# Two steps of a hand-written order moved by one slot: a transpose on TensorE and a rotary product on VectorE

## The chip, the cores and the metric

The kernel runs on one core of a Trainium2 chip. The metric is the device time of one execution in microseconds (us), the median of three runs. The engines are named as the profile names them: PE is TensorE (PEld its weight loads), DVE is VectorE, ACT is ScalarE, POOL is GpSimd, SP is SyncE, which only issues DMAs here.

## The reference

Two layers on x of 16 x 512 x 256 (batch, tokens, width). Each layer normalizes x, and adds an attention branch and a second branch to it. In layer 0 the branches are a grouped attention (16 query heads, 4 key heads of 64, with a bias per head) and a block of a small causal attention (16 heads of 16) followed by a mixture of 8 experts. The part that the change touches belongs to the small attention of layer 0:

```python
def _mha(x, w_qkv, w_o):                 # x: 16 x 512 x 256, H = 16 heads, HD = 16
    q, k, v = jnp.split(x @ w_qkv, 3, axis=-1)
    ...
    q = _rope(q, cos, sin)
    k = _rope(k, cos, sin)
    scores = jnp.einsum('bhqd,bhkd->bhqk', q, k) / jnp.sqrt(jnp.float32(HD))
    scores = jnp.where(causal, scores, -jnp.inf)
    attn = jax.nn.softmax(scores, axis=-1)
    y = jnp.einsum('bhqk,bhkd->bhqd', attn, v)
    ...
```

## The kernel before

Layer 0 runs as a pipeline over the 16 batches. Each batch f has a frame of 128 slots (`FRAME`, slot number r = n % 128), and every engine walks the same slots in its own program. What an engine does in a slot is written out by hand as tests on r; the order of these tests is the order of the engine's instructions. An engine never passes a waiting instruction: what stands behind it waits too. Engines meet only through semaphores.

**Slots 0 to 63** hold the small attention, one unit (one head, one query tile of 128) per slot. Scores are computed twice. `scores(u)` on PE (L648) puts the scores of a unit into a bank, `row_max(u)` on DVE (L961) takes the negated maximum of each row. Four units (four heads) make a quad. `split(q)` on POOL (L1408 to L1414, four small instructions) cuts the four maxima into three bf16 parts, `turn(q)` on PE (L653) transposes them, and `place(q)` on ACT (L1228) copies them under the queries, so that the second, transposed product, `turned_scores(u)` on PE (L665, L666), comes out with the maximum already subtracted. `exponentials(u)` on ACT (L1240) and `values_of(q)` on PE (L680) follow, `turn_out` on DVE (L1032, L1034) after each fourth quad. The second pass runs 11 slots behind the first; its last 11 units are packed two to a slot into slots 64 to 69 (`TAIL`).

**Slots 64 to 127** hold the grouped attention of the same batch: `scores_g(p)` on PE (L699), `biased_max` on DVE (L974), `exponentials_g` on ACT (L1248), `scale` on POOL (L1420), `turn_g` on PE (L710) and `values_g` (L727). `scores_g(f, 0)` waits for all 64 row maxima of the batch (`s.max_ready`), `scores_g(f, 1)` for all 16 placed quads.

**Between them** stand the projections of this and the next batch c = f + 1. `fill_qk(c, j, d)` on PE (L792) makes the query and key rows for the next small attention in one of two banks, and `products(c, k)` on DVE (L1026, L1027) reads such a bank, multiplies by the cosine and the sine, and gives the bank back. They are there for c up to 15, so in the frames of the batches 0 to 14 and in a first frame ahead of them, not in the last. After layer 0 come the experts and layer 1, which the change does not touch.

Of the kernel before, what the change touches and what calls it, by code (L numbers as in the profile page):

```python
# [449 lines left out]
def layer0(nc, a, x1_d, xf_d, gt_d, bias_d, K):  # L450

    ctx = ExitStack()
    with ctx:
# [120 lines left out]
        def there(c):  # L574
            return 0 <= c < B
# [61 lines left out]
        with nc.Block() as block:  # L637
            @block.tensor
            def _(pe):
# [10 lines left out]
                def turn(q):  # L650
                    pe.wait_ge(s.split, 4 * q + 4)
                    wait(pe, s.max_placed, q)
                    nc.tensor.transpose(MAXT[:, 0:P // 2].bitcast(BF16), max_parts[:, q % 2, :], ident_b[:, :]).then_inc(s.max_turned, 1)  # L653
# [192 lines left out]
                for n in range(FIRST, LAST):  # L846
                    f, r = n // FRAME, n % FRAME
                    c = f + 1
                    if there(f):
                        if r < 64:  # L850
                            scores(UNITS * f + r)
                        if r % 4 == 3 and 7 <= r < 64:
                            turn(QUADS * f + (r - 7) // 4)
                        if 11 <= r < 64:
                            turned_scores(UNITS * f + r - 11)
                        for u in TAIL.get(r, ()):
                            turned_scores(UNITS * f + u)
                        if r % 4 == 0 and 16 <= r <= 64:
                            values_of(QUADS * f + (r - 16) // 4)
                        if r == 65:  # L860
                            turn(QUADS * f + 15)
                        if r in (67, 69, 71):
                            values_of(QUADS * f + 13 + (r - 67) // 2)
                        if r in (64, 66):
                            scores_g(f, (r - 64) // 2)
                        if r >= 68 and r % 4 == 0:
                            scores_g(f, (r - 64) // 2)
                            scores_g(f, (r - 64) // 2 + 1)
                        if r >= 70:
                            turn_g(f, (r - 70) // 2, r % 2)  # L870
                        if r >= 75 and r % 8 in (3, 7):
                            values_g(f, (r - 75) // 8, (r - 75) // 4 % 2)
# [65 lines left out]
            def _(dve):  # L938
# [79 lines left out]
                def products(c, k):  # L1018
                    key = ("qk", c, k)
                    a2, e = divmod(k, 2)  # L1020
                    if k == 0 and c > 0:
                        dve.wait_ge(s.placed[1], 64 * c)
                    if k == 2:
                        dve.wait_ge(s.low_done, 4 * c + 2)
                    dve.wait_ge(s.w_ready, W.count(key))
                    nc.vector.tensor_tensor(arena[:, e, :], W.bank(key)[:, :], cos[:, :], ALU.mult)  # L1026
                    nc.vector.tensor_tensor(arena[:, 3 - e, :], W.bank(key)[:, :], sin[:, :], ALU.mult).then_inc(W.emptied(key)[0], 1)  # L1027
# [102 lines left out]
                for n in range(FIRST, LAST):  # L1130
                    f, r = n // FRAME, n % FRAME
                    c = f + 1
                    if there(f):
                        if r < 64:
                            row_max(UNITS * f + r)
                        if r >= 64:
                            biased_max(f, (r - 64) // 2, r % 2)
                        if r >= 67 and r % 2:
                            reciprocal_g(f, (r - 67) // 2)
                        if r >= 71 and r % 2:  # L1140
                            copy_g(f, (r - 71) // 2)
                    if there(f - 1):
                        if r == 1:
                            reciprocal_g(f - 1, 31)
                        if r in (1, 3, 5):
                            copy_g(f - 1, 29 + (r - 1) // 2)
                        if r == 28:
                            add_wo(f - 1, 0)
                        if r == 59:
                            add_wo(f - 1, 1)  # L1150
                        if r in (24, 26, 32, 37, 41, 48):
                            router(f - 1, 1 + (24, 26, 32, 37, 41, 48).index(r))
                        if r == 53:
                            copy_gT(f - 1)
                    if there(f):
                        if r in (3, 6):
                            rope(f, 0, (r - 3) // 3)
                        if r in (8, 11):
                            rope(f, 1, (r - 8) // 3)
                        if r in (14, 16):  # L1160
                            rope(f, 2, (r - 14) // 2)
                        if r in (42, 45):
                            rope(f, 3, (r - 42) // 3)
                        if r in (82, 86):
                            rope(f, 4, (r - 82) // 4)
                        if r in (30, 46, 62):
                            turn_out(f, (r - 30) // 16)
                        if r == 73:
                            turn_out(f, 3)
                        if r in (52, 78):  # L1170
                            turn_back(f, (r - 52) // 26)
                        if r in (94, 102):
                            add_out(f, (r - 94) // 8)
                        if r == 104:
                            dve.wait_ge(s.ssq2, NT * (f + 1))
                            nc.vector.tensor_scalar(mean_sq2[:, :], ssq2[:, :], 1.0 / D, RMS_EPS, ALU.mult, ALU.add).then_inc(s.mean_sq2, 1)
                        if 107 <= r < 111:
                            scale_rms2(f, r - 107)
                        if r == 119:
                            router(f, 0)  # L1180
                    if there(c):
                        if r == 17:
                            dve.wait_ge(s.ssq, NT * (c + 1))
                            nc.vector.tensor_scalar(mean_sq[:, :], ssq[:, :], 1.0 / D, RMS_EPS, ALU.mult, ALU.add).then_inc(s.mean_sq, 1)
                        if 20 <= r < 24:
                            scale_rms(c, r - 20)
                        if r in (34, 39):
                            products(c, (r - 34) // 5)
                        if r in (63, 66):
                            products(c, 2 + (r - 63) // 3)  # L1190
                    if c == 0 and r == 0:
                        for t in range(NT):
                            statistics(0, t)
                        variance(0)
                        for t in range(NT):
                            centre(0, t)
                    if there(c + 1):
                        if 114 <= r < 118:
                            statistics(c + 1, r - 114)
                        if r == 120:  # L1200
                            variance(c + 1)
                        if 123 <= r < 127:
                            centre(c + 1, r - 123)
                    if c == 0:
                        if r == 25:
                            make_bias(0, 6)
                        if r == 40:
                            make_bias(6, 12)
                        if r == 67:
                            make_bias(12, 16)  # L1210

            @block.scalar
            def _(act):
# [120 lines left out]
                for n in range(FIRST, LAST):  # L1334
                    f, r = n // FRAME, n % FRAME
                    c = f + 1
                    if there(f):
                        if r % 4 == 3 and 7 <= r < 64:
                            place(QUADS * f + (r - 7) // 4)
                        if 11 <= r < 64:  # L1340
                            exponentials(UNITS * f + r - 11)
                        for u in TAIL.get(r, ()):
                            exponentials(UNITS * f + u)
                        if r == 65:
                            place(QUADS * f + 15)
                        if r >= 65:
                            exponentials_g(f, (r - 65) // 2, (r - 65) % 2)
                        if r >= 72 and r % 2 == 0:
                            copy_g(f, (r - 72) // 2)
                        if r >= 80 and r % 8 == 0:  # L1350
                            copy_out_g(f, (r - 80) // 8)
# [1029 lines left out]
```

## Time and profile before

| | |
|---|---|
| median of three runs | 4324.55 us (4323.59 to 4331.27) |
| the profiled execution's own time | 4331.27 us |
| its span, first to last instruction | 4329.4 us |
| mean granted TensorE clock | 0.974 of full speed |
| PE busy | 3895.7 us, 90% |
| DVE busy | 3007.5 us, 69% |
| ACT busy | 2581.9 us, 60% |
| POOL busy | 2412.5 us, 56% |

The 16 turns of a last quad, `turn(15)` of each frame, tell where the frames lie: the last `place` of a frame starts at 163.6 us in the first and at 2689.4 us in the last, so that a frame takes some 168.4 us. Busy shares are of the whole span. A timeline row gives the start in us, the length, the engine, the line of the kernel, the operation, what it writes and reads, how many instructions were merged into the row, and in brackets the idle time of the engine before it and what ended it. PEclk is the granted share of TensorE's full clock.

### The profile page before, as it was taken

To read this page: it belongs to the slowest core of one execution; us is meant where nothing else is said; L and a number is where in the kernel's file an instruction comes from. 1 tells how busy PE (TensorE), PEld (TensorE's weight loads), DVE (VectorE), ACT (ScalarE), POOL (GpSimd) and SP (SyncE) were. 2 spreads that over 40 slices of the span, in tenths; PEclk is the share of its full clock that TensorE was granted. 3 is DMA by queue.
4 is the path that set the end of the run, shared out by engine and by line. 5 is a ranking of instruction groups with operands and counts; after the bars stand their busy time and mean duration, and the time that the engine had idled before them with its cause. 6 is when DMAs were issued, how large, how long until landed. Compare 5 with 4: busy or idle time off the path is not lost. (4 is left out here: it accounts for less than half of the span.)

```text
span 4329.4 us, 105712 instructions
## 1 busy us (share of the span) xinstructions
PE 3895.7 (90%) x37596; PEld 2560.4 (59%) x37596; DVE 3007.5 (69%) x8821; ACT 2581.9 (60%) x6209; POOL 2412.5 (56%) x3854
## 2 busy tenths in 40 slices
PE   3999999999999999999999999739599999999998
PEld 1565656556656556656565566526366666666666
DVE  4676776776777767767767676561577778778786
ACT  2656556556566566565565565402377777777776
POOL 3656557566576575565665664525455545555552
PEclk7999999999999999999999999959799999999999
DMA  4323334334243243343342432223422424334231
GB/s 128 72 77 86 80 76 94 74 89 94 59 104 79 70 91 77 75 89 79 84 94 66 97 83 66 69 75 61 66 53 48 69 46 59 61 48 68 46 56 26
DMA packets 168566, 317.06 MB, mean 73 GB/s; under 512 B 21680, under 2 KB 112112, under 8 KB 162928
## 3 DMA queue, kind: packets, MB, share of 16 engines
q1 hardware_dynamic: 162928, 300.88, 32.6%
q0 software_dynamic: 3968, 5.25, 0.7%
q8 instruction: 305, 5.00, 0.5%
q10 hardware_dynamic: 1152, 4.19, 0.3%
q14 instruction: 213, 1.74, 0.2%
HBM read 126.66 MB, written 32.59 MB: 37 GB/s over the span
## 5 line engine op out<-in xcount | busy, mean ns | idle before, releaser
L1420 POOL TENSOR_SCALAR l_prob_wo<-l_prob_wo,l_recip_g 128x384 f32<-128x384 f32 (+3 forms) x768 | 926.8, 1217 | 265.5 <-DVE l_recip_g L980 261.5
L1871 DVE TENSOR_REDUCE l_neg_max<-l_bank 128x1 f32<-128x512 f32 x1024 | 680.2, 684 | 260.6 <-PE l_bank L1710 258.9
L1997 ACT ACTIVATE l_pts<-l_bank 128x512 f32<-128x512 f32 x1024 | 593.0, 596 | 297.3 <-PE l_bank L1725 288.4
L1248 ACT ACTIVATE l_prob_wo<-l_prob_wo,l_neg_max_g 128x128 f32<-128x128 f32 (+3 forms) x1024 | 571.2, 559 | 299.1 <-DVE l_neg_max_g L974 293.2
L961 DVE CUSTOM_DVE_ANT_0 l_bank<-l_bank,l_mask 128x128 f32<-128x128 f32 (+3 forms) x1024 | 500.7, 500 | 318.0 <-PE l_bank L648 309.7
L1240 ACT ACTIVATE l_pts<-l_bank 128x128 f32<-128x128 f32 (+3 forms) x1024 | 437.3, 436 | 424.3 <-PE l_bank L666 407.7
L974 DVE CUSTOM_DVE_ANT_0 l_prob_wo<-l_bank,l_bias 128x128 f32<-128x128 f32 (+3 forms) x1024 | 475.9, 483 | 285.8 <-PE l_bank L699 263.3
L710 PE MATMUL l_bank<-ident,l_prob_wo 128*128 128x128 f32 x2560 | 428.4, 284 | 83.6 <-POOL l_prob_wo L1420 40.5
L710 PEld LDWEIGHTS l_bank<-ident,l_prob_wo 128*128 128x128 f32 x2560 | 291.0, 141 | 318.0 <-issue 180.1
L1710 PE MATMUL l_bank<-next_ks,l_qs 96*128 96x512 bf16 x1024 | 393.5, 385 | 46.6 <-DVE l_neg_max L1871 23.2
L1725 PEld LDWEIGHTS l_bank<-l_qs,next_ks 128*128 128x128 bf16 x4096 | 303.5, 97 | 181.3 <-ACT l_pts L1997 30.6
L1725 PE MATMUL l_bank<-l_qs,next_ks 128*128 128x128 bf16 x4096 | 395.4, 218 | 0.9 <-ACT l_pts L1997 0.7
L699 PE MATMUL l_bank<-l_kT,l_qT 64*128 64x128 f32 (+3 forms) x2048 | 356.3, 462 | 24.7 <-DVE l_neg_max_g L974 22.0
L2085 POOL CAST next_max_parts<-l_neg_max 128x4 bf16<-128x4 f32 x256 | 71.3, 278 | 514.5 <-DVE l_neg_max L1871 514.5
L648 PE MATMUL l_bank<-l_ks,l_qs 96*128 96x128 bf16 (+3 forms) x1024 | 307.3, 305 | 55.5 <-DVE l_neg_max L961 43.8
L741 PE MATMUL l_bank<-l_xnT,l_w 128*128 128x512 f32 x640 | 340.8, 616 | 0.3 <-DVE l_arena L1016 0.3
L727 PE MATMUL l_bank<-l_pts,l_v 128*64 128x256 f32 (+1 forms) x3072 | 334.7, 353 | 2.6 <-ACT l_pts L1258 0.8
L665 PE MATMUL l_bank<-l_qs,l_ks 128*128 128x128 bf16 x2560 | 310.0, 220 | 21.9 <-ACT l_pts L1240 20.7
L1408 POOL CAST l_max_parts<-l_neg_max 128x4 bf16<-128x4 f32 x256 | 49.4, 193 | 502.0 <-DVE l_neg_max L961 501.7
L665 PEld LDWEIGHTS l_bank<-l_qs,l_ks 128*128 128x128 bf16 x2560 | 197.5, 98 | 157.9 <-ACT l_pts L1240 61.8
L764 PE MATMUL l_bank<-l_prob_wo,l_outT 128*128 128x256 f32 x1024 | 274.5, 393 | 12.4 <-DVE l_bias L1016 9.2
L1739 PE MATMUL l_bank<-l_pts,next_vpad 128*32 128x128 f32 x8192 | 277.0, 275 | 4.6 <-ACT l_pts L1997 1.0
(262 smaller groups left out, 8042.7 us busy)
## 6 DMA issues: line engine op xcount, KB each, us to landing
l_bias<-bias SPq DMA_DIRECT2D x128, 512.0 KB, 4.4
l_qs<-l_parts SPq DMA_DIRECT2D x192, 128.0 KB
l_qs<-l_qs SPq DMA_DIRECT2D x96, 256.0 KB
l_x<-in_x SPq DMA_DIRECT2D x32, 512.0 KB, 5.0
l_kT<-l_bias SPq DMA_DIRECT2D x128, 128.0 KB, 3.2
l_qT<-l_arena SPq DMA_DIRECT2D x128, 128.0 KB, 3.0
l_qT<-l_bias SPq DMA_DIRECT2D x128, 128.0 KB, 3.0
l_prob_wo<-in_Wo SPq DMA_DIRECT2D x16, 1024.0 KB, 4.7
```

Source lines behind the costliest of these rows:

```text
L665: m = nc.tensor.matmul(to[:, j * P:(j + 1) * P], ks[:, h, j * P:(j + 1) * P], qs[:, h, qt * P:(qt + 1) * P], start=True, stop=j < qt)
L699: nc.tensor.matmul(G4[(v + i) % 4][:, 0:w], qT[half, g, qt * P:(qt + 1) * P], kT[half, g // 2, 0:w], start=True, stop=True).then_inc(s.g_s ...
L710: m = nc.tensor.transpose(PT[i][:, j * P:(j + 1) * P], prob[qt][:, i, j * P:(j + 1) * P], ident[:, :])
L961: nc.vector.tensor_tensor_reduce(S[u % 2][:, 0:w], S[u % 2][:, 0:w], mask[:, T - w:T], -1.0, 3.0e38, ALU.add, ALU.min, neg_max[:, k:k + 1] ...
L974: nc.vector.tensor_tensor_reduce(prob[qt][:, i, :], G4[v % 4][:, 0:w], bias[:, g % 2, i, T - w:T], -1.0 / ROOT, 3.0e38, ALU.add, ALU.min, ...
L1240: nc.scalar.activation(pts[:, q % 2, i, 0:w, :], TB[u % 2][:, 0:w * P].rearrange("p (j q) -> p j q", j=w), ACT.Exp, scale=DS ** -0.5).then ...
L1248: nc.scalar.activation(prob[qt][:, i, :], prob[qt][:, i, :], ACT.Exp, bias=neg_max_g[:, k:k + 1], scale=-1.0, accum_out=sums_g[:, k:k + 1] ...
L1420: nc.gpsimd.tensor_scalar(prob[qt][:, i, :], prob[qt][:, i, :], recip_g[:, k:k + 1], None, ALU.mult).then_inc(s.g_scaled, 1)
L1710: nc.tensor.matmul(S[n % SB][:, :], qs[b % 2][0:96, h, qt * P:(qt + 1) * P], ks[b % 2][0:96, h, :], start=True, stop=True).then_inc(s.scor ...
L1725: m = nc.tensor.matmul(TB[u % 2][:, j * P:(j + 1) * P], ks[b % 2][:, h, j * P:(j + 1) * P], qs[b % 2][:, h, qt * P:(qt + 1) * P], start=Tr ...
L1871: nc.vector.tensor_reduce(neg_max[:, n % (2 * UNITS):n % (2 * UNITS) + 1], S[n % SB][:, :], AX.X, ALU.max, negate=True).then_inc(s.max_rea ...
L1997: nc.scalar.activation(pts[:, q % 2, u % H, :, :], TB[u % 2][:, :].rearrange("p (j q) -> p j q", j=NT), ACT.Exp, scale=DS ** -0.5).then_in ...
```

## The change

Two steps move by one slot in every frame of layer 0. `turn(15)`, the transpose of the last quad's maxima, goes from slot 65 to slot 64 on PE, and `place(15)`, its copy on ACT, with it. `products(c, 2)` goes from slot 63 to slot 62 on DVE; `products(c, 3)` stays in slot 66. No instruction is added or removed, and POOL and SP keep their order.

```diff
@@ PE
-                        if r == 65:
+                        if r == 64:
                             turn(QUADS * f + 15)
@@ DVE
-                        if r in (63, 66):
-                            products(c, 2 + (r - 63) // 3)
+                        if r in (62, 66):
+                            products(c, 2 + (r - 62) // 4)
@@ ACT
-                        if r == 65:
+                        if r == 64:
                             place(QUADS * f + 15)
```

On PE, in the second batch's frame, where `l_max_parts` are the cut maxima, the transpose now stands behind the values of quad 12 (L680) and ahead of the first grouped scores (L699):

```order
 L680 MATMUL l_bank<-l_pts,l_vpad 32x128 [waits l0_out_turned,l0_exp_ready]
 L680 MATMUL l_bank<-l_pts,l_vpad 32x128 x3
+L653 MATMUL l_bank<-ident_b,l_max_parts 128x128 [waits l0_max_placed,l0_split]
 L699 MATMUL l_bank<-l_kT,l_qT 128x128 [waits l0_placed1,l0_g_max,l0_placed0,l0_max_ready]
 L699 MATMUL l_bank<-l_kT,l_qT 128x128
```

It moved up from behind the turned scores of units 55 and 56 (L665, L666), where it stood ahead of the second half of a projection (L792):

```order
 L665 MATMUL l_bank<-l_qs,l_ks 128x128 x2
 L666 MATMUL l_bank<-ident_b,l_mask_b 128x128
-L653 MATMUL l_bank<-ident_b,l_max_parts 128x128 [waits l0_max_placed,l0_split]
 L792 MATMUL l_bank<-l_projT,l_w_qkv 128x512
 L665 MATMUL l_bank<-l_qs,l_ks 128x128 [waits l0_exp_ready]
```

So its wait for the cut (`l0_split`) now stands ahead of the first grouped scores, of a projection and of two units of turned scores. On DVE, at the same seam, `l_neg_max` is the row maximum of unit 63 and `l_arena` takes the products:

```order
 L1032 STREAM_TRANSPOSE l_blocks<-l_bank 128x512 [waits l0_scaled,l0_pv_ready]
 L1034 RECIPROCAL l_recip<-l_blocks 128x16 [waits l0_out_turned]
-L961 ISA l_bank,l_neg_max<-l_bank,l_mask 128x512 [waits l0_scores_ready]
-L961 ISA l_neg_max 128x1
 L1026 TENSOR_TENSOR l_arena<-l_bank,l_cos 128x512 [waits l0_w_ready,l0_low_done]
 L1027 TENSOR_TENSOR l_arena<-l_bank,l_sin 128x512
+L961 ISA l_bank,l_neg_max<-l_bank,l_mask 128x512 [waits l0_scores_ready]
+L961 ISA l_neg_max 128x1
```

The last row maximum of the frame now stands behind both products.

## Rows read from the trace of the kernel before

**Rows 1.** Waits of PE, 152 to 2700 us: line, releaser, us, times, longest

```profile
PE l_bank L710 <- POOL l_prob_wo L1420: 35.9, 60, 1.1
...
PE l_bank L699 <- DVE l_neg_max_g L974: 22.0, 14, 2.4
...
PE l_bank L699 <- DVE l_neg_max L961: 2.5, 15, 0.2
```

**Rows 2.** Windows, one frame: stretch, length, busy us per engine, PEclk

```profile
999.00:1167.40 168.40, 157.15 (x1318) 100.65 (x1318) 118.77 (x431) 102.72 (x283) 104.48 (x143) 1.00 0.35 83
```

**Rows 3.** Timeline of DVE: start, us, engine, line, op, tiles, count, idle before

```profile
1007.06 0.67 DVE L961 CUSTOM_DVE_ANT_0 l_bank<-l_bank,l_mask 128x512 f32<-128x512 f32 x1
...
1007.65 0.68 DVE L1026 TENSOR_TENSOR l_arena<-l_bank,l_cos 128x512 f32<-128x512 f32 x1
1008.25 0.68 DVE L1027 TENSOR_TENSOR l_arena<-l_bank,l_sin 128x512 f32<-128x512 f32 x1
1008.85 0.28 DVE L974 CUSTOM_DVE_ANT_0 l_prob_wo<-l_bank,l_bias 128x128 f32<-128x128 f32 x1
```

**Rows 4.** The timeline of POOL right behind

```profile
1007.86 0.19 POOL L1408 CAST l_max_parts<-l_neg_max 128x4 bf16<-128x4 f32 x1 [4.62 <-DVE l_neg_max L961]
...
1008.67 0.21 POOL L1414 TENSOR_TENSOR l_max_parts<-l_max_rest,l_max_parts 128x4 bf16<-128x4 f32 x1
```

**Rows 5.** The timeline of PE at the seam of the frame

```profile
1007.25 0.43 PE L680 MATMUL l_bank<-l_pts,l_vpad 128*32 128x128 f32 x8
1007.85 0.49 PE L699 MATMUL l_bank<-l_kT,l_qT 64*128 64x128 f32 x4 [0.17 <-DVE l_neg_max L961]
...
1009.62 0.22 PE L653 MATMUL l_bank<-ident_b,l_max_parts 128*128 128x128 bf16 x1
1009.68 1.08 PE L792 MATMUL l_bank<-l_projT,l_w_qkv 128*128 128x512 f32 x2
1010.59 0.33 PE L665 MATMUL l_bank<-l_qs,l_ks 128*128 128x128 bf16 x3
...
1010.82 0.33 PE L665 MATMUL l_bank<-l_qs,l_ks 128*128 128x128 bf16 x3
...
1012.06 0.34 PE L665 MATMUL l_bank<-l_qs,l_ks 128*128 128x128 bf16 x3 [0.22 <-ACT l_pts L1240]
...
1012.53 0.38 PE L665 MATMUL l_bank<-l_qs,l_ks 128*128 128x128 bf16 x4
```

**Rows 6.** The timeline of the last frame, POOL and PE

```profile
2688.67 0.20 POOL L1414 TENSOR_TENSOR l_max_parts<-l_max_rest,l_max_parts 128x4 bf16<-128x4 f32 x1
...
2688.93 0.10 PEld L653 LDWEIGHTS l_bank<-ident_b,l_max_parts 128*128 128x128 bf16 x1 [0.26 <-POOL l_max_parts L1414]
```

**Rows 7.** The timeline of PE, at six places far apart

```profile
403.94 0.73 PE L699 MATMUL l_bank<-l_kT,l_qT 64*128 64x512 f32 x2 [1.67 <-DVE l_neg_max_g L974]
...
575.25 1.22 PE L699 MATMUL l_bank<-l_kT,l_qT 64*128 64x512 f32 x2 [2.32 <-DVE l_neg_max_g L974]
...
586.25 0.33 PE L710 MATMUL l_bank<-ident,l_prob_wo 128*128 128x128 f32 x1 [1.10 <-POOL l_prob_wo L1420]
...
1082.10 0.70 PE L699 MATMUL l_bank<-l_kT,l_qT 64*128 64x512 f32 x2 [1.31 <-DVE l_neg_max_g L974]
...
1091.54 0.33 PE L710 MATMUL l_bank<-ident,l_prob_wo 128*128 128x128 f32 x1 [1.10 <-POOL l_prob_wo L1420]
...
2785.52 0.48 PE L764 MATMUL l_bank<-l_prob_wo,l_outT 128*128 128x256 f32 x1 [2.31 <-DMA l_prob_wo<-in_Wo]
```

**Rows 8.** The windows view behind four of those waits

```profile
403.90:407.90 4.00, 3.96 (x16) 2.75 (x17) 3.93 (x14) 2.83 (x8) 1.78 (x2) 0.57 0.00 0
575.20:579.20 4.00, 3.95 (x17) 2.44 (x17) 3.65 (x13) 2.58 (x8) 1.78 (x2) 0.58 0.01 2
1082.10:1086.10 4.00, 4.00 (x30) 3.12 (x30) 3.93 (x14) 2.83 (x8) 1.78 (x2) 1.00 0.01 4
2785.50:2789.50 4.00, 3.98 (x18) 3.53 (x19) 0.00 (x0) 0.00 (x0) 0.00 (x0) 1.00 0.00 0
```

## The prediction

> **What bounds the kernel.** I read the busy shares of the page first, then the waits of PE over layer 0, then the seam at slots 62 to 69 in the timeline, one engine after the other. In the frame from 999.0 to 1167.4 us PE is busy for 157.15 of 168.40 us, while DVE has 118.77, ACT 102.72 and POOL 104.48 [rows 2]. So in layer 0 PE is the bound, and what makes it stand still is paid unless a later wait of PE becomes shorter for it. The list of its waits [rows 1] has one at this very seam: the first grouped scores (L699) wait for the last row maximum (L961) in 15 frames, 2.5 us in all, 0.17 each. Small as it is, it says that DVE, at that point, is the one that is late. DVE has no idle time before the row maximum of unit 63: the row has no bracket [rows 3]. Anything put ahead of it delays it in full.
>
> **Products moved ahead of the last row maximum.** The row maximum starts at 1007.06, the first product at 1007.65, the second at 1008.25, and the next instruction at 1008.85 [rows 3]. Two products take 0.60 each from start to start, 1.20 together. Their input is there in time, since the bank was filled two slots before. So after the change the products start at 1007.06 and the row maximum at 1008.26, 1.20 later. Alone, this would hold the first grouped scores, which already end a wait on that maximum, by 1.20 us.
>
> **The cut behind it.** POOL's first step starts at 1007.86, 0.80 after the row maximum's start, and its fourth step runs from 1008.67 to 1008.88 [rows 4]. All of it hangs on the maximum, and so comes 1.20 later: the cut is done at 1010.08. POOL had been idle for 4.62 us before it and has room.
>
> **The turn moved up.** Today PE comes to `turn(15)` at 1009.62, when the cut has long been done. In its new place it stands behind the values of quad 12, which end at 1007.25 + 0.43 = 1007.68 [rows 5]. How fast it follows the cut when PE stands waiting is shown by the last frame, which has no fillers: the cut ends at 2688.67 + 0.20 = 2688.87, and the turn's weight load starts at 2688.93, with the wait put down to L1414 [rows 6]. With 0.07 for that, the turn starts at 1010.15. The turn takes 0.06 of PE's time (1009.62 to 1009.68), so that the first grouped scores start at 1010.21 instead of 1007.85 [rows 5]: 2.36 later. PE stands still from 1007.68 to 1010.15, 2.47 us, and behind the waiting transpose stand the grouped scores, the projection and the turned scores 55 and 56; DVE's `biased_max` and ACT's exponentials wait for these. The transpose alone, with the products left where they are, would have cost 2.36 - 1.20 = 1.16.
>
> **What comes back.** The turn is gone from its old place: 0.06. On ACT, `place(15)` no longer stands between the exponentials 56 and 57; it runs in the time in which ACT has nothing to do. Today unit 59's turned scores wait 0.22 for an exponential, and unit 60's start at 1012.53, 0.47 after those of unit 59, where the units 57 and 58 stand 0.23 apart (1010.59, 1010.82) [rows 5]. So 0.22 + 0.24 = 0.46 of waiting goes. It can't be less than nothing, and I take it in full. That PE gets its bank from products 2 sooner is worth nothing: no wait of PE in [rows 1] is for them.
>
> A frame then costs 2.36 - 0.06 - 0.46 = 1.84 us. There are 15 such frames: 27.6 us. The last frame has no products, and so no 1.20; it pays 1.16 - 0.52 = 0.64. The frame ahead of the first has no row maximum and pays nothing. Sum at full clock: 28.2 us.
>
> **The clock.** A standstill of 2.47 us is longer than nearly all that PE has in layer 0 today: in the list of waits the longest is 2.4 [rows 1]. Those that come near it tell what may follow. After waits of 1.67 (at 403.94) and 2.32 us (at 575.25) [rows 7] the granted clock over the next 4 us is 0.57 and 0.58; after one of 1.31 us (at 1082.10) it stays at 1.00, but after one of 2.31 us (at 2785.52) also [rows 8]. So PE falls to 1.2 GHz behind most standstills of this size, not behind all. The price: from the end of the wait to the same later step takes 586.25 - 575.25 = 11.00 us at the lower clock and 1091.54 - 1082.10 = 9.44 at full clock [rows 7], 1.56 more. From both sides, nothing is the least, and the most is half of the slow time: a mean of 0.58 over 4.00 us is 3.36 us at half rate, 1.68 lost. I take 1.56, since behind the new standstill PE's stream is as dense as there, and a share of three frames in four, an estimate between two of three and all: 15 x 0.75 x 1.56 = 17.6 us.
>
> The Trainium skill (TensorE: Matmul & The Clock Gate, section on how the clock gate's oscillation bites in real kernels) warns of idle gaps of PE longer than this one; by that rule this standstill would leave the clock alone, and the sum would be the 28.2 us alone. The trace does not agree: waits of 1.67 and 2.32 us were followed by the low clock.
>
> **Sum:** 28.2 + 17.6 = 45.8 us. The profiled execution, 4331.27 us around a span of 4329.4, is the slowest of the three and holds some of those low-clock stretches itself, so against it the sum would be 4377. The median of the runs is 4324.55; I add to this: 4370 us.
>
> **Rivals.**
> *The standstill comes, the clock holds.* For it: the 2.31 us wait without a fall, and the small bf16 matmuls around the seam, which are closely packed. Against it: the two others. It gives 4324.55 + 28.2 = 4353.
> *Not slower: the grouped attention eats the delay.* PE waits 35.9 us in all for POOL's scaling (L1420) in layer 0 and 22.0 for DVE's L974 [rows 1], some 2.2 and 1.5 per frame, together more than 1.84. If POOL and DVE kept a pace of their own there, PE would find their work done and the waits would shrink by what was lost, and only the 0.52 that comes back would be left: 15 x 0.52 = 8 us faster, 4317; no change where half of it goes so. It decides whether the first scaling starts on time in spite of the later scores. Against it: each scaling needs the sums of exponentials of grouped scores, and all of them stand behind the waiting transpose, so POOL starts late by the same amount; a wait inside a loop that PE itself feeds moves along with it.
> *Nothing comes back and the clock always falls:* 15 x (2.36 + 1.68) = 61 us, 4385.
> *The change doesn't do what it says*, that is, PE runs other matmuls past the waiting transpose: in the last frame nothing passed it while its weights waited [rows 6]. I give it no more than is in the second rival.
>
> **How the numbers follow.** Standstill with falls of the clock in most frames: 0.55, 4362 to 4379. Standstill with the clock up in nearly all: 0.25, 4347 to 4358. Nothing comes back and all fall: 0.08. Eaten in the grouped attention: 0.07, of which 0.03 comes out faster and 0.04 the same. Part eaten, between 4333 and 4347: 0.05. The range of 8 in 10 leaves out the not-slower case, the part eaten, and the upper end of the worst: 4345 to 4386. A measurement of this kernel tells 0.2%, 8.6 us, from no change. Slower by more than that: 0.92; within it: 0.05; faster: 0.03.
>
> **What would show it.** In the changed kernel's waits of PE a line for L653 released by POOL's L1414, near 15 x 2.4 us, should be there, and the 0.17 us waits of L699 on L961 should be gone. The row maximum of unit 63 should start 1.20 us later behind `turn_out`, the grouped scores 2.36 later behind the values of quad 12, and `place(15)` should stand ahead of exponential 55. The windows view behind the seam should show about 0.6 of the clock in some 11 of 15 frames; if it shows 1.00 in most, the second term falls. The prediction is wrong if the grouped half of a frame becomes shorter by more than 0.5 us, or if L653 waits less than 2 us.

## The result, and the profile after

The changed kernel takes 4392.37 us (median of 4 runs, 4388.15 to 4399.78) against 4326.45 us of the kernel before (median of 4): 1.0155 times as long, 95% interval 1.0143 to 1.0168, some 66 us more. The direction and the place were forecast, the size was not: 45.8 us were forecast for these 66, and 4392 lies above the range that ended at 4386. One execution of a kernel of the experiments below, the transpose alone, ran in a slow state (5060 us at a mean granted clock of 0.741) and is left out of that kernel's median.

The page of the changed kernel, its first line and PE's line of part 1 (busy us, share, instructions): PE has 27.5 us more busy time than before for the same 37596 instructions, a first sign that it did the same work at a lower clock for longer.

```profile
span 4385.1 us, 105712 instructions
PE 3923.2 (89%) x37596; PEld 2574.9 (59%) x37596; DVE 3009.0 (69%) x8821; ACT 2583.3 (59%) x6209; POOL 2416.3 (55%) x3854
```

The waits of PE in layer 0 of the changed kernel (line, releaser: us in all, times, longest), which answer to [rows 1]:

```profile
PE l_bank L653 <- POOL l_max_parts L1414: 37.4, 16, 2.7
PE l_bank L710 <- POOL l_prob_wo L1420: 34.9, 57, 1.1
...
PE l_bank L699 <- DVE l_neg_max_g L974: 19.8, 14, 1.6
```

The wait for the cut is new, 37.4 us in 16 frames. The 15 waits of L699 for the last row maximum are gone. The waits for POOL's scaling have not shrunk by more than 1.0 us.

The seam of the frame in the changed kernel, from the timelines of DVE, POOL, PE and ACT (start, us, engine, line, operation, tiles), to be read beside [rows 3 to 5]:

```profile
1020.39 0.63 DVE L1026 TENSOR_TENSOR l_arena<-l_bank,l_cos 128x512 f32<-128x512 f32 x1
1020.94 0.68 DVE L1027 TENSOR_TENSOR l_arena<-l_bank,l_sin 128x512 f32<-128x512 f32 x1
1021.53 0.69 DVE L961 CUSTOM_DVE_ANT_0 l_bank<-l_bank,l_mask 128x512 f32<-128x512 f32 x1
```

```profile
1022.35 0.20 POOL L1408 CAST l_max_parts<-l_neg_max 128x4 bf16<-128x4 f32 x1 [5.77 <-DVE l_neg_max L961]
...
1023.16 0.21 POOL L1414 TENSOR_TENSOR l_max_parts<-l_max_rest,l_max_parts 128x4 bf16<-128x4 f32 x1
```

```profile
1020.32 0.29 PE L665 MATMUL l_bank<-l_qs,l_ks 128*128 128x128 bf16 x2 [0.67 <-ACT l_pts L1240]
...
1020.59 0.43 PE L680 MATMUL l_bank<-l_pts,l_vpad 128*32 128x128 f32 x8
1023.42 0.23 PE L653 MATMUL l_bank<-ident_b,l_max_parts 128*128 128x128 bf16 x1 [2.41 <-POOL l_max_parts L1414]
1023.63 0.80 PE L699 MATMUL l_bank<-l_kT,l_qT 64*128 64x128 f32 x4
1024.36 2.07 PE L792 MATMUL l_bank<-l_projT,l_w_qkv 128*128 128x512 f32 x2
```

```profile
1023.69 0.58 ACT L1228 COPY l_qs<-l_bank 32x512 bf16<-32x512 bf16 x1 [2.61 <-PE l_bank L653]
1026.79 0.89 ACT L1240 ACTIVATE l_pts<-l_bank 128x256 f32<-128x256 f32 x2 [2.52 <-PE l_bank L666]
```

The products push the row maximum back by 1021.53 - 1020.39 = 1.14 us, the cut follows it, and PE stands still for 2.41 us ahead of the transpose. Then comes what the sum had too small: the grouped scores take 0.80 us instead of 0.49 [rows 5], the half projection behind them 2.07 instead of 1.12. PE runs at half its clock. The two lines of the kernel before that answer to the first and the last of PE's lines here:

```profile
1006.98 0.28 PE L665 MATMUL l_bank<-l_qs,l_ks 128*128 128x128 bf16 x2 [0.67 <-ACT l_pts L1240]
...
1008.27 1.12 PE L792 MATMUL l_bank<-l_projT,l_w_qkv 128*128 128x512 f32 x2
```

The wait of 0.67 us for an exponential, just ahead of the seam, is there in both kernels; it becomes important below.

The windows view of the changed kernel, 10 us from 2 us behind the start of the row maximum of unit 62, of the first frame, the sixth, the seventh and the last (stretch, length, busy us of PE, PEld, DVE, ACT, POOL, then PEclk):

```profile
159.00:169.00 10.00, 7.21 (x77) 4.40 (x71) 5.06 (x16) 5.64 (x17) 2.87 (x7) 1.00 0.00 0
...
1020.90:1030.90 10.00, 7.43 (x64) 4.29 (x58) 3.62 (x13) 4.12 (x12) 1.36 (x5) 0.83 0.00 1
...
1192.90:1202.90 10.00, 7.59 (x50) 4.16 (x49) 2.58 (x11) 3.56 (x11) 1.36 (x5) 0.66 0.00 0
...
2739.20:2749.20 10.00, 8.75 (x74) 5.45 (x75) 2.10 (x13) 6.08 (x17) 2.05 (x6) 0.66 0.01 2
```

The granted clock in this stretch is 1.00 in one frame of 16, 0.83 in seven (3.4 us at the lower level, 1.2 GHz, since (1 - 0.83) / 0.5 x 10 = 3.4) and 0.66 in eight (6.8 us). Such a stretch at the lower level is called a fall here, a long one where it lasts 6.8 us. In the kernel before it is 1.00 in all 16.

**Where the 66 us are.** As a ruler I take the distance from the row maximum of unit 62 to the ninth grouped row maximum (L974) of the same frame. In the kernel before it is 16.84 us in each of the frames 0 to 14. In the changed kernel it is:

| frames | PEclk behind the seam | distance | more than before | of it at full clock | of it from the clock |
|---|---|---|---|---|---|
| first | 1.00 | 18.69 | 1.85 | 1.85 | 0 |
| seven | 0.83 | 20.17 to 20.37 | 3.33 to 3.53 | 1.85 | mean 1.58 |
| seven | 0.66 | 21.18 to 21.78 | 4.34 to 4.94 | 1.85 | mean 2.71 |

The standstill itself costs 15 x 1.85 = 27.8 us, the falls 7 x 1.58 + 7 x 2.71 = 30.0, the last frame 2.65 (15.92 to 18.57). Together 60.4 us. The split is good to about 1 us: in later frames without a fall (of the kernel "changed, wait ahead filled" below) the ruler is 18.73 and not 18.69, and one of the seven long frames (21.78) also stood still for 2.73 us instead of 2.41. The two profiled executions lie only 4385.1 - 4329.4 = 55.7 us apart, since that of the kernel before had three falls behind its wait for x (two of them in [rows 7, 8]), which, with the longer waits of 1.67 to 2.38 us ahead of them, made three of its frames 2.3, 2.5 and 3.1 us longer than the usual 168.4; that of the changed kernel had none there. 60.4 - 7.9 = 52.5 leaves 3 us of the 55.7 without a name.

### The profile page after: what moved, and what is told of

It is laid out like the page before. It is cut to its first block and busy times, and to the rows that moved or that the text cites. A ratio compares the mean times of both kernels' runs of the same rounds, so it can differ in the third digit from the quotient of the medians.

```text
span 4385.1 us, 105712 instructions
## 1 busy us (share of the span) xinstructions
PE 3923.2 (89%) x37596; PEld 2574.9 (59%) x37596; DVE 3009.0 (69%) x8821; ACT 2583.3 (59%) x6209; POOL 2416.3 (55%) x3854
## 5 line engine op out<-in xcount | busy, mean ns | idle before, releaser
L974 DVE CUSTOM_DVE_ANT_0 l_prob_wo<-l_bank,l_bias 128x128 f32<-128x128 f32 (+3 forms) x1024 | 476.1, 483 | 342.5 <-PE l_bank L699 319.6
L699 PE MATMUL l_bank<-l_kT,l_qT 64*128 64x128 f32 (+3 forms) x2048 | 359.3, 465 | 19.8 <-DVE l_neg_max_g L974 19.8
L648 PE MATMUL l_bank<-l_ks,l_qs 96*128 96x128 bf16 (+3 forms) x1024 | 308.0, 306 | 55.7 <-DVE l_neg_max L961 43.4
L665 PE MATMUL l_bank<-l_qs,l_ks 128*128 128x128 bf16 x2560 | 315.8, 224 | 16.9 <-ACT l_pts L1240 16.9
L665 PEld LDWEIGHTS l_bank<-l_qs,l_ks 128*128 128x128 bf16 x2560 | 203.4, 101 | 164.0 <-ACT l_pts L1240 60.0
```

The costliest lines, as they stand in the source:

```text
L665: m = nc.tensor.matmul(to[:, j * P:(j + 1) * P], ks[:, h, j * P:(j + 1) * P], qs[:, h, qt * P:(qt + 1) * P], start=True, stop=j < qt)
L974: nc.vector.tensor_tensor_reduce(prob[qt][:, i, :], G4[v % 4][:, 0:w], bias[:, g % 2, i, T - w:T], -1.0 / ROOT, 3.0e38, ALU.add, ALU.min, ...
```

## Experiments

The first two rows are the result; all others are compared with runs of the kernel before on the same chip, whose median was 4329.6 to 4331.0 us there. The ratios are estimates over the executions and not quotients of the medians shown. Falls are counted in the profiled execution, as above: frames with PEclk below 1.00 in the 10 us stretch behind the seam.

| kernel | median us | ratio, 95% interval | frames with a fall | ruler at full clock, us |
|---|---|---|---|---|
| before | 4326.45 | 1 | 0 of 16 | 16.84 |
| changed | 4392.37 | 1.0155 (1.0143 to 1.0168) | 15 of 16, 8 long | 18.69 |
| transpose alone | 4359.29 | 1.0074 (1.0054 to 1.0094) | 12 of 16, 1 long | 17.58 |
| products alone | 4362.89 | 1.0072 (1.0056 to 1.0089) | 12 of 15, 1 long | 18.00 |
| changed, standstill filled | 4363.31 | 1.0076 (1.0057 to 1.0096) | 0 of 15 | 18.74 |
| the same, copy in slot 65 | 4367.54 | 1.0081 (1.0064 to 1.0098) | 0 of 15 | 19.29 |
| changed, standstill half filled | 4363.14 | 1.0078 (1.0062 to 1.0095) | 1 of 15 | 18.73 |
| transpose alone, wait ahead filled | 4341.53 | 1.0026 (1.0016 to 1.0036) | 1 of 16 | 17.58 |
| changed, wait ahead filled | 4375.78 | 1.0103 (1.0078 to 1.0128) | 9 of 16, 2 long | 18.73 |
| before, x loaded earlier | 4299.63 | 0.9932 (0.9915 to 0.9949) | 0 of 16 | 16.84 |
| changed, x loaded earlier | 4362.22 | 1.0074 (1.0057 to 1.0090) | 16 of 16, 5 long | none |

"Of 15" leaves out the last frame, which has no products and, where only the standstill is filled, no filling; in the three kernels with a filled or half filled standstill that frame had a fall. The three executions of the transpose alone lie between 4357.5 and 4365.1 us.

### The transpose alone, the products alone

The theory is that each edit makes PE stand still, that their costs at full clock add up, and that the clock is the rest. The rival is that one of the two edits is harmless.

```diff
 # transpose alone: PE and ACT
-                        if r == 65:
+                        if r == 64:
 # products alone: DVE
-                        if r in (63, 66):
+                        if r in (62, 66):
```

> Only the transpose and its copy move (slot 64); the products stay in slot 63. Theory (a standstill of PE, and a fall of the clock where it is long): PE waits for the cut some 1.2 us per frame (L653 on L1414, near 16 x 1.2 = 19 us), 1.16 - 0.52 = 0.64 us per frame at full clock, about 10 us in all: 4336 us, and PEclk stays up behind most seams, since waits of 1.31 to 1.63 us were mostly not followed by a fall. Rival (any standstill at this seam is followed by a fall): 10 + 15 x 1.7 = 36 us, 4362. Second rival (the transpose is not what costs, the products are): 4326.

> Only products 2 move (slot 62); the transpose stays in slot 65. Theory: the first grouped scores wait for the row maximum of unit 63 for 0.17 + 1.20 = 1.37 us in 15 frames (L699 on L961, 20.5 us in all), 1.20 us per frame at full clock, 18 us: 4344 us if the clock holds. Rival (any standstill at this seam is followed by a fall): 18 + 15 x 1.7 = 43 us, 4369. Second rival (only the transpose costs): 4326.

The waits of PE, first of the transpose alone, then of the products alone:

```profile
PE l_bank L653 <- POOL l_max_parts L1414: 19.8, 16, 1.3
```

```profile
PE l_bank L699 <- DVE l_neg_max L961: 20.1, 15, 1.6
```

19 us and 20.5 us had been expected for them. At full clock the ruler is longer by 17.58 - 16.84 = 0.74 us (expected 0.64) and by 18.00 - 16.84 = 1.16 us (expected 1.20). They add up to 1.90; both edits together cost 1.85. So neither is harmless, and this part of the sum was right. But the theory that the clock would mostly stay up behind these shorter standstills (4336 and 4344 us) missed: both medians are near the rival that lets the clock fall behind every standstill here, 4359.3 and 4362.9 us for 4362 and 4369. The windows view of the transpose alone, one of the four frames without a fall and one of the twelve with:

```profile
499.60:509.60 10.00, 8.35 (x81) 4.76 (x74) 6.15 (x21) 6.19 (x18) 3.97 (x8) 1.00 0.01 2
...
1010.90:1020.90 10.00, 8.35 (x73) 4.92 (x67) 4.69 (x16) 5.22 (x15) 2.35 (x6) 0.83 0.00 1
```

1.2 us of standstill were enough in 12 of 16 frames, while a wait of 1.31 us in the grouped half was not followed by a fall [rows 7, 8]. Nor is that wait a single case. The nine kernels that keep the wait for x have 126 such waits of L699 on L974 in their traces: none of the 102 of at most 1.63 us was followed by a fall, and 14 of the 24 of 1.67 us or more were. So at one place length does count, but the same length weighs more at the seam. What is at the seam and not there is asked further down.

### The standstill filled with work

```diff
 # on top of the change, on PE in slot 64, ahead of turn(15)
+                            for _ in range(13 if there(c) else 0):
+                                nc.tensor.matmul(MAXT[:, P:T], ident_b[:, :], ks[:, 0, 0:T - P], start=True, stop=True)
```

> Both moves, and 13 extra matmuls (128x384 bf16 into unused columns of the bank of the transposed maxima, their result is never read) on PE ahead of the transpose in the 15 frames with products: PE works for 13 x 0.16 = 2.1 us of the 2.41 us in which it stood still, and nothing else is changed. Theory (the excess over 28 us is the clock): the wait for the cut shrinks to some 0.3 us, PEclk stays at 1.00 behind the seams, each frame costs the 1.84 us of the later grouped scores, and the time is 4326 + 28 = 4354. Rival (the excess has another cause: the later maximum, the order on ACT or DVE): the time stays at 4392, whatever the clock does.

PE's timeline of this kernel at the seam; the transpose now waits 0.19 us and the grouped scores start 0.20 behind it:

```profile
1014.81 0.42 PE L680 MATMUL l_bank<-l_pts,l_vpad 128*32 128x128 f32 x8
1015.17 2.29 PE L862 MATMUL l_bank<-l_ks,ident_b 128*128 128x384 bf16 x13
1017.65 0.23 PE L653 MATMUL l_bank<-ident_b,l_max_parts 128*128 128x128 bf16 x1 [0.19 <-POOL l_max_parts L1416]
```

Its windows view of the same seam:

```profile
1015.10:1025.10 10.00, 9.41 (x90) 5.63 (x84) 5.01 (x16) 5.58 (x17) 2.87 (x7) 1.00 0.01 2
```

Nothing is done earlier than in the changed kernel: the grouped scores are as late as there. Yet the clock stays up in all 15 frames, and 13 useless matmuls a frame bring the excess over the kernel before from 66 us down to 4363 - 4331 = 32 us. The 34 us between are near the 30.0 counted above for the falls. The rival, 4392 whatever the clock does, is out. 4354 had been expected, 9 us less than measured. Of these, 4.5 are the base, as the kernel before took 4331.0 us on this chip and not 4326.45. Falls behind the wait for x can be a part of the rest: the profiled execution (4367.8 us) had four, two of 3.4 us and two of 10.2 us (at 1608 and 1783 us), in frames of 173.6 to 175.6 us where frames without any fall take 170.3 to 170.9.

### The copy back in its old slot

```diff
 # on top of the filled kernel, on ACT
-                        if r == 64:
+                        if r == 65:
                             place(QUADS * f + 15)
```

> As the filled one, but with ACT's copy of the transposed maxima back in slot 65, behind the exponentials 55 and 56. Theory: the 0.46 us that came back per frame came from this copy's move, so it goes again: 15 x 0.46 = 7 us above the filled one, 4361, and unit 59's turned scores wait about 0.2 us for an exponential again. Rival (the return comes from the products that no longer stand between the last maximum and the first biased maximum): the same time as the filled one.

The ruler goes from 18.74 to 19.29: 0.55 us per frame (0.46 had been expected). 19.29 is 2.45 above the 16.84 of the kernel before, and the grouped scores start 2.45 us later than there (in the sixth frame, 4.77 us behind the row maximum of unit 62 for 2.32). So with the copy back the delay is paid in full: all of what comes back is from the copy's move, none of it from the products. The medians, 4 us apart, are within the spread of the runs and would not have told it.

### What a fall depends on

Ahead of the standstill PE waits 0.67 us for an exponential and then works for 0.70. Three kernels change one of these stretches each.

```diff
 # half filled: on top of the change, ahead of turn(15)
+                            for _ in range(6 if there(c) else 0):
+                                nc.tensor.matmul(MAXT[:, P:T], ident_b[:, :], ks[:, 0, 0:T - P], start=True, stop=True)
 # wait ahead filled: on top of the transpose alone, or of the change, in TAIL
+                            if u == 54:
+                                for _ in range(4):
+                                    nc.tensor.matmul(MAXT[0:64, P:T], ident_b[:, 0:64], ks[:, 0, 0:T - P], start=True, stop=True)
                             turned_scores(UNITS * f + u)
```

> The changed kernel with 6 instead of 13 extra matmuls ahead of the transpose: 2.41 us of standstill become about 1.4 us behind 1 us of work, and the grouped scores come 1.85 us late as before. Theory (what PE did just ahead of a standstill counts, not its length alone): with 1 us of dense work between the 0.67 us wait and this standstill the clock falls in clearly fewer frames than the 12 of 16 of the transpose alone, whose standstill is 1.2 us; 5 or less, 4362 us or less. Rival (the length of the standstill decides): 1.4 us is longer than 1.2, so 12 or more frames fall, 28 + 12 x 1.7 = 48 us above the kernel before, 4379.

> The transpose alone in slot 64, with 4 extra matmuls (128x384 bf16 with a 64-column weight) in the 0.67 us in which PE waits for an exponential ahead of unit 54's turned scores; the 1.2 us standstill stays as it is. Theory (the two waits, 0.67 and 1.2 us with 0.7 us of work between, are felt together): with the first one filled the clock falls in few frames, 5 or less of 16, and the time is 4330 + 10 + 5 x 1.6 = 4348 us or less. Rival (only the length of the longer standstill counts): falls in 12 frames as before, 4362.

> The changed kernel with 4 extra matmuls (64-column weight) in the 0.67 us ahead of unit 54's turned scores; the 2.41 us standstill stays whole. Theory (work ahead of a standstill shields from a fall only where the standstill is short; 2.41 us is enough by itself in most places): falls in 10 or more of 16 frames, but those that last 6.8 us become fewer than 7, 4330 + 28 + 10 x 1.7 = 4375 to 4388. Rival (the wait of 0.67 us ahead is what tips it, whatever follows): falls in 5 frames or less, 4366 or less.

The wait for the cut in the three kernels, in this order:

```profile
PE l_bank L653 <- POOL l_max_parts L1416: 21.1, 16, 1.6
```

```profile
PE l_bank L653 <- POOL l_max_parts L1417: 19.3, 16, 1.2
```

```profile
PE l_bank L653 <- POOL l_max_parts L1417: 36.9, 16, 2.7
```

The second is the cleanest comparison. Its standstill is that of the transpose alone (19.3 us for 19.8), its ruler at full clock is the same (17.58), and only 4 matmuls fill a wait 0.7 us earlier. Falls drop from 12 frames to one, that of the last frame, and the time from 4359.3 to 4341.5 us. Nor is that one lucky trace: nine executions lie between 4338.1 and 4343.4 us. The half filled kernel agrees: a standstill of about 1.3 us behind a microsecond of added work, and one fall in 15 frames. The windows view of the kernel with the wait ahead filled, in its sixth frame:

```profile
1007.70:1017.70 10.00, 8.39 (x81) 4.75 (x74) 6.16 (x21) 6.24 (x18) 3.95 (x8) 1.00 0.01 2
```

With the whole 2.41 us left, filling the wait ahead helps less: 9 of 16 frames still fall, two of them long. That is between the two expectations (10 or more, 5 or less), nearer to the first, and so is the time, 4375.8 us for 4375 to 4388. So both count: how long PE stands still, and how idle it was in the microseconds ahead. They don't settle each single case. In the transpose alone all 15 frames with products have the same waits at the seam (0.67 us, then 1.25), and 11 of them fall while 4 don't; what tells these apart stays open here, and no run measures a limit.

### Away from the seam: the load of x

The waits of [rows 7] at L974 come from DVE, which waits for the next batch's x. SP issues this load behind a bias load that isn't due yet.

```diff
+                    if there(f) and there(c + 1):
+                        sp.wait_ge(s.xp_ready, 2 * (f + 1))
+                        sp.dma_start(x[:, :, :], a["x"][c + 1]).then_inc(s.x_loaded, 16)
                     if there(f):
                         load_bias(f, 7)
-                    if there(f) and there(c + 1):
-                        sp.wait_ge(s.xp_ready, 2 * (f + 1))
-                        sp.dma_start(x[:, :, :], a["x"][c + 1]).then_inc(s.x_loaded, 16)
```

> The kernel before, with one step of SP's order changed: the load of the next batch's x is issued ahead of the last bias load of the frame and not behind it. Theory: the wait of DVE for x, behind which PE waits for L974 14 times (22.0 us in the kernel before, with three falls of the clock behind it), goes almost wholly: 14 x 1.4 + 3 x 1.6 = 24 us less, 4306. Rival (the bias load, now behind x, comes late instead, or the load waits for the sum of x on POOL as long as before): no change, 4330, with a wait of L974 for the bias in its place.

> The changed kernel with the same step of SP changed. Theory (the cost at the seam is independent of the wait for x): again some 14 x 1.4 = 20 us less than the changed kernel, 4372, and the distance to x_early stays near 62 to 66 us, with falls at the seam in 14 or 15 frames. Rival (the falls keep their place because the frame's length and the wait for x line them up): with frames of another length the falls behind the seam come in fewer frames, and the distance is under 50 us.

SP's timeline of the kernel before with this step: x is issued 5.4 us ahead of the bias.

```profile
1054.55 0.35 SPq L1606 DMA_DIRECT2D l_x<-in_x  x1
1059.91 0.33 SPq L1547 DMA_DIRECT2D l_bias<-bias  x1
```

4299.63 us, 0.9932 of the kernel before (0.9915 to 0.9949): faster than both kernels of this case, though by less than 1%. L974 is no longer among what L699 waits for. With the change on top it is 4362.22, 62.6 us more. Either kernel gains 30 us by the step, where 24 and 20 had been expected; where the rest comes from stays open. The cost at the seam doesn't need the wait for x, and the falls at the seam stay when the frames get another length: 16 of 16.

The windows view of that last kernel, its first and its second frame:

```profile
158.90:168.90 10.00, 7.60 (x45) 4.16 (x37) 2.41 (x11) 3.44 (x11) 1.35 (x5) 0.66 0.00 0
330.60:340.60 10.00, 7.56 (x66) 4.43 (x58) 3.54 (x13) 4.12 (x12) 1.35 (x5) 0.83 0.01 2
```

## Why the prediction missed

**The bound and the place: right.** PE was the bound; the new wait stands where it was put, with the length it was given: 2.41 us for 2.47 in a plain frame, 37.4 us in all for "near 15 x 2.4".

**The products, the cut, the transpose: right.** The maximum came 1.14 us later for 1.20, the grouped scores 2.45 for 2.36, the parts cost 0.74 and 1.16 for 0.64 and 1.20.

**What comes back: right.** 0.46 was taken, 0.55 measured, and it is the copy's move. The sum at full clock was 1.84 a frame; the first frame of the changed kernel, without a fall, shows 1.85.

**The clock: this step failed, in both of its factors.** It had a share of three frames in four and a price of 1.56 us, 17.6 us in all. 14 of the 15 frames fell, and seven of them for 6.8 us instead of 3.4, at 2.71 us each. The short falls cost 1.58, near the 1.56 read from [rows 7]. So the term should have been 30.0 us, and the last frame, which was given no fall, had one too. The share was taken from three single waits elsewhere, as if the length of a wait were all that counts. The row with 2.31 us and no fall [rows 7, 8], which pulled it down, is no rule for its place: the same wait, 2.31 to 2.63 us at the end of layer 0, is in all 11 traces, and a fall follows it in 8 of them. That PE had waited 0.67 us just ahead of the seam was in the timeline and was not used; with that wait filled, 8 of 15 frames fell instead of 14. The long falls were seen nowhere in layer 0 of the kernel before, and so were not in the range either: its worst case put every fall at 1.68 us.

The rule of the Trainium skill weighed there (TensorE: Matmul & The Clock Gate, section on the clock gate's oscillation in real kernels), to avoid idle gaps longer than this one, would have left the clock out of the sum. The trace does not agree: behind standstills of 1.2 us the clock fell in 12 of 16 frames.

**The median as a base.** The sum was added to the median of the runs and not to the profiled execution. With 27.8 + 30.0 + 2.65 = 60.4 on top of 4326.45 one is at 4386.9, 5.5 us short of the median. On top of the profiled execution, 4331.27, it would be 4391.7; that this is nearer is no argument for it, since that execution holds falls behind its wait for x that the changed kernel's didn't have. Where the 5.5 us are stays open; the falls behind the wait for x differ from run to run and may be a part of it.

**The rivals.** The grouped attention ate nothing: its waits for POOL's scaling went from 35.9 to 34.9 us. Nothing passed the waiting transpose. The clock did not hold, as the rival of 4353 us had it. The rival that came nearest by its number, 4385 us, let the clock fall in all 15 frames, which was nearly so, but its other half was wrong: 0.55 us a frame came back. That the two errors, nothing coming back and no long falls, nearly cancel in it is luck.

## What to carry to other kernels

A step that waits should not be moved up in an in-order engine ahead of work that is ready: price the wait by the time at which its last input is done, with the cost of each edit that makes this input later added to it. Where the engine is PE, price the clock behind the wait too, and look at how idle PE was just ahead; a wait that costs nothing by itself can tip the next one over. If a standstill can't be avoided, ready work moved into it, even a useless matmul, can pay for itself: 4 of them a frame saved 18 us on top of the transpose alone. The better cure is not to make the standstill: no kernel with an edit at this seam was as fast as the same kernel without it.

## What the runs showed of the hardware

- How long a fall lasts goes with where it begins. In the changed kernel's frames with products, the falls that began well inside the standstill (3.0 to 4.0 us behind the start of unit 62's row maximum; PE stands still from 2.2 to 4.6) lasted 6.8 us, and those that began from 0.2 us ahead of its end on (4.4 to 6.4 us) lasted 3.4. With x loaded earlier it is the same: 3.1 to 3.8 us and long, 5.8 to 6.3 and short. Behind the shorter standstills of the single edits 22 of 24 falls were short; the two long ones, one in each kernel, began earliest there, at 3.1 and 3.0 us. Why is not shown.
- At the lower clock the half projection of two 128x512 matmuls took 2.07 us (at 1024.36 in the changed kernel), 1.12 at full clock (at 1008.27 in the kernel before).
- A fall of 3.4 us cost 1.58 us in a stretch in which PE also waits for ACT, almost the 1.7, half of 3.4, that a PE that never waits would lose.
